# 16-head attention: the scores of a unit's eight heads from the two halves of the array's rows

### What is the reference?

```python
q = (query @ Wq + bq).reshape(B, Nq, H, D).transpose(0, 2, 1, 3)
k = (key_value @ Wk + bk).reshape(B, Nkv, H, D).transpose(0, 2, 1, 3)
v = (key_value @ Wv + bv).reshape(B, Nkv, H, D).transpose(0, 2, 1, 3)
attn = jnp.einsum('bhqd,bhkd->bhqk', q, k) * scale
attn = jnp.clip(attn, -CLAMP, CLAMP)            # layer 1 only
attn = softmax(attn, axis=-1)
x = jnp.einsum('bhqk,bhkd->bqhd', attn, v).reshape(B, Nq, Cq)
return x @ Wo + bo
```

### What does the change do?

Before, one matmul of a unit's scores used all 128 rows of the array with keys that are zero outside a head's 16 rows; the first matmul gave heads 0 to 3, the second heads 4 to 7. Now the first takes only rows 0 to 63 (the dimensions of heads 0 to 3) and the second rows 64 to 127 (heads 4 to 7). The two share one `kbd` of half the width: column block `a` holds head `a` in the upper rows and head `a + 4` in the lower. The mask for it, `in_half`, comes from one added reduction of the head mask. Number and columns of the matmuls stay (2 x 308 per unit), and so does the place of their results in PSUM.

```diff
     HG = 8
+    RG = 2
+    HR = HG // RG
...
-            kbd = k2.sb("kbd", [P, DC, NB, HG, KV])
+            kbd = k2.sb("kbd", [P, DC, NB, HR, KV])
+            in_half = k2.sb("in_half", [P, HR])
...
-                    for n in range(2):
-                        last = nc.tensor.matmul(score_ps[:, g % 2, n, 0:4 * KV], qT[:, t % 2, m, :],
-                                                kbd[:, m, t % NB, 4 * n:4 * n + 4, :], start=True, stop=True)
+                    for j in range(RG):
+                        rows = slice(j * P // RG, (j + 1) * P // RG)
+                        last = nc.tensor.matmul(score_ps[:, g % 2, j, 0:HR * KV], qT[rows, t % 2, m, :],
+                                                kbd[rows, m, t % NB, :, :], start=True, stop=True)
                     last.then_inc(scored, 1)
...
                 dve.wait_ge(kT_done, 2)
+                step.done(nc.vector.tensor_reduce(in_half[:, :], S.headmask[:, :].rearrange("p (j a) -> p a j", a=HR), AX.X, ALU.add))
                 for m in range(DC):
                     for b in range(NB):
                         step.done(nc.vector.tensor_tensor(
-                            kbd[:, m, b, :, :], kT[:, m, b * KV:(b + 1) * KV].unsqueeze(1).to_broadcast([P, HG, KV]),
-                            S.headmask[:, :].unsqueeze(2).to_broadcast([P, HG, KV]), ALU.mult))
+                            kbd[:, m, b, :, :], kT[:, m, b * KV:(b + 1) * KV].unsqueeze(1).to_broadcast([P, HR, KV]),
+                            in_half[:, :].unsqueeze(2).to_broadcast([P, HR, KV]), ALU.mult))
```

### Where does the old version spend its time?

One profiled execution on the slowest core, in us unless ns is written; L12 is line 12 of the kernel. 1 busy time (PEld: TensorE's weight loads), 2 busy tenths in 40 slices (PEclk: granted clock), 3 DMA queues, 4 the chain that ended last, 5 costly groups with the idle time before them and its releaser, 6 DMA issues. The chain is left out here.

```text
span 2213.5 us, 28483 instructions
## 1 busy us (share of the span) xinstructions
PE 1753.0 (79%) x9410; PEld 1084.6 (49%) x9411; DVE 1126.3 (51%) x1775; ACT 804.6 (36%) x1267; POOL 675.6 (31%) x474
## 2 busy tenths in 40 slices
PE   3757799999997796886489956993898998549990
PEld 1424344444445575445357645772343443438880
DVE  5785777676774675463522244556332443650002
ACT  4255344444444354663333323552010221622220
POOL 2311757789862200000011022000221442612215
PEclk9578899999998898898699986996899999659995
DMA  3000000000000000305411114004344885975433
GB/s 118 0 1 33 1 1 1 1 1 1 1 1 1 21 1 1 65 1 220 158 34 33 31 44 179 1 16 176 133 178 158 280 292 192 380 268 156 152 109 116
DMA packets 96935, 196.70 MB, mean 89 GB/s; under 512 B 19014, under 2 KB 59168, under 8 KB 96576
## 3 DMA queue, kind: packets, MB, share of 16 engines
q1 hardware_dynamic: 68704, 121.49, 14.8%
q0 software_dynamic: 21984, 73.55, 10.8%
q10 hardware_dynamic: 6144, 0.31, 0.2%
HBM read 131.61 MB, written 63.70 MB: 88 GB/s over the span
## 5 line engine op out<-in xcount | busy, mean ns | idle before, releaser
L1376 DVE TENSOR_REDUCE peak_l0nb<-aux_ps_l0nb 128x2 f32<-128x1024 f32 x123 | 149.8, 1218 | 102.5 <-PE aux_ps_l0nb L1128 102.5
L1297 ACT ACTIVATE probs_l0nb<-st_ps_l0nb 128x1024 f32<-128x1024 f32 x128 | 124.7, 1024 | 100.5 <-PE st_ps_l0nb L1159 100.5
L2842 PE MATMUL y_ps_l_up<-w_up_l3w,xT_l_up 128*128 x312 | 144.3, 607 | 6.6 <-issue 5.2
L2842 PE MATMUL y_ps_l_gate<-w_gate_l3g,xT_l_gate 128*128 x312 | 142.2, 600 | 0.4 <-ACT xT_l_gate L2861 0.4
L2842 PE MATMUL y_ps_l_down<-w_down_l3n,xT_l_down 128*128 x624 | 141.5, 380 | 0.0
L1172 PE MATMUL out_ps_l0nb<-probs_l0nb,v_l0nb 128*64 128x512 f32 x512 | 135.2, 618 | 0.0
L2533 POOL DMA_INDIRECT xb_l_gate<-xn_scratch,tokengate_l3w x39 | 37.1, 951 | 286.6 <-issue 195.5
L2842 PEld LDWEIGHTS y_ps_l_down<-w_down_l3n,xT_l_down 128*128 128x128 f32 x624 | 116.1, 191 | 14.3
L1395 DVE TENSOR_TENSOR total_l0nb<-probs_l0nb 128x1024 f32<-128x1024 f32 x64 | 110.8, 1733 | 4.4 <-ACT probs_l0nb L1297 4.4
L2886 DVE COPY yb_l_gate<-y_ps_l_gate 128x1024 f32<-128x1024 f32 x39 | 47.7, 1224 | 104.7 <-PE y_ps_l_gate L2842 104.7
L2533 POOL DMA_INDIRECT xb_l2nb<-xn_scratch,token_l2n x23 | 22.1, 960 | 252.1 <-PE xT_ps_l2nb L2596 126.5
(11 more groups left out here) (591 smaller groups left out, 3918.3 us busy)
## 6 DMA issues: line engine op xcount, KB each, us to landing
l_y_gate<-yb_l_gate SPq DMA_DIRECT2D x39, 512.0 KB, 3.2
l_y_up<-yb_l_up SPq DMA_DIRECT2D x39, 512.0 KB, 4.7
w_l2w<-L_ffn_w_dram SPq DMA_DIRECT2D x16, 1024.0 KB, 11.8
w_gate_l3g<-L_w_gateT_dram SPq DMA_DIRECT2D x8, 1024.0 KB, 14.6
w_up_l3w<-L_w_upT_dram SPq DMA_DIRECT2D x8, 1024.0 KB, 12.5
l_inter<-w_gate_l3g SPq DMA_DIRECT2D x16, 512.0 KB
w_down_l3n<-L_w_downT_dram SPq DMA_DIRECT2D x8, 1024.0 KB, 10.5
l_y_down<-yb_l_down SPq DMA_DIRECT2D x39, 128.0 KB, 1.7
```

The lines of the kernel that those rows point to most:

```text
L1297: nc.scalar.activation(probs[:, p % RING, :, :], st_ps[:, j, :, :], ACT.Exp, scale=DH ** -0.5)\
L1376: nc.vector.tensor_reduce(peak2[:, u % 2, r // 2, r % 2, :], row_banks(number)[0][:, :, :], AX.X, ALU.max).then_inc(aux_empty, 1)
L2842: last = nc.tensor.matmul(y_ps[:, r % 2, n * WIDE:(n + 1) * WIDE], xT[:, r % 2, c * P:(c + 1) * P], w[:, ds(e, 1), c, n * WIDE:(n + 1) * W ...
```

### How long did it take before?

| | |
|---|---|
| time, median of 3 | 2219.4 us (2217.41 to 2220.18) |
| the profiled execution: time, span | 2215.21 us, 2213.5 us |
| busy in the span | TensorE matmul 1753.0 us (79%), weight loads 1084.6 (49%), VectorE 1126.3 (51%), ScalarE 804.6 (36%), GpSimd 675.6 (31%) |
| granted TensorE clock, mean | 0.885 |
| score matmuls (both layers): first and last start | 738.1 and 1468.7 us |
| two records of a score matmul, one | 423 ns (median, 256 records) |

### What was expected?

TensorE was taken to set the pace in both 16-head attentions. Scores 33 us plus keys 4 made 37, less 3 for VectorE and worse-hidden weight loads gave 34 us saved: 2185 us, range 2178 to 2199.

### Did it help?

Change in run time: -0.62%.

The changed kernel takes 2204.6 us (median of 4, 2203.05 to 2206.46) against 2218.4 us before (median of 4; the 2219.4 above is that of the first 3): a ratio of 0.9938, with a 95% interval of 0.9921 to 0.9955. That is 13.8 us less (10.0 to 17.5 by the interval), not the 34 us that were forecast. The profiled executions had spans of 2203.1 and 2213.5 us.

What follows compares the result with a forecast made beforehand.

Steps and rivals of the forecast that it cites:

- the 34 us that were forecast: Whole kernel: 33 us from the scores and 4 from building the keys, less 3 us, predicted as 2185 us.
- TensorE sets the pace in both layers: In the two 16-head attentions: TensorE busy 18.41 of 20 us in the first, VectorE 16.15, nearly a second limit there.
- the 3 us taken off for VectorE and for weight loads hidden worse: Allowance against the 37 us gain: VectorE's 5.95 us per two units against TensorE's 6.33, and loads behind shorter passes.
- The two halves run at once: Score passes over 64 rows: alternating halves overlap almost fully; the rival, halves one after the other, gave about 2225 us.
- The scores fall from 1.04 to 0.52 us and all of it is off the path: Score products per unit on TensorE: 32 units in each of two layers, 64 x 0.52 = 33 us saved.
- The price: Cost of half-row passes from existing pairs: eight of 64 rows by 512 columns 1.92 us, four of 128 rows 1.98.
- Keys of half the width save 2 us a layer ahead of the first projection: Building block-diagonal keys: 4.50 us to 2.25, one small reduction added, about 2 us saved per layer, 4 in all.

### Why the forecast had the direction right and the size wrong

The main cause: a change of TensorE between matmuls of 128 rows and of 64 rows costs about 0.18 us on average, and the split put two such changes, 0.36 us or 23 us in all, into the 64 units. Splitting the rows took the four score passes of a unit from 1.04 to 0.52 us, as forecast, and the changes took 0.36 of that away again, 0.20 of it inside the scores (0.72 from start to start), 0.09 us before them and 0.07 us behind. The period of two units fell from 7.37 to 7.04 us, 0.165 us a unit, 10.6 us in the two layers instead of 33, and the kernel went from 2218.4 to 2204.6 us.

Point by point, by what was forecast:

- TensorE sets the pace in both layers: right. It is busy 18.41 of 20 us before and after, and both layers keep the period of 7.04 us although layer 3 has less work on VectorE. Of the 3 us taken off for VectorE and for weight loads hidden worse, VectorE needed none there; the loads needed far more, as the third point shows.
- The two halves run at once: right, also for passes as short as 308 columns. With the scores issued twice, the second four passes cost 0.52 us.
- The scores fall from 1.04 to 0.52 us and all of it is off the path, but for a share of those 3 us for loads hidden worse: wrong, the step that failed. The place was named, but the changes took 64 x 0.36 = 23 us. The price came from the feed-forward part of layer 1, where eight passes of 64 rows lasted 1.92 us from 931.16 to 933.08, close to the 1.98 us of four passes of 128 rows. The 1.98 is the length up to the end of the group's last record; from start to start it takes 1.91 us (933.08 to 934.99). That comparison hid the cost, for the groups alternate there and each pays for the changes at its ends. The weight loads of the kernel before, in that stretch:

```profile
931.16 0.30 PEld L1968 LDWEIGHTS rec_ps_l1na<-hid_l1na,wd_l1na 64*128 64x128 f32 x4 [0.76 <-issue]
931.70 0.19 PEld L1968 LDWEIGHTS rec_ps_l1na<-hid_l1na,wd_l1na 64*128 64x128 f32 x2 [0.24 <-issue]
932.12 0.19 PEld L1968 LDWEIGHTS rec_ps_l1na<-hid_l1na,wd_l1na 64*128 64x128 f32 x2 [0.24 <-issue]
933.08 0.30 PEld L1958 LDWEIGHTS hid_ps_l1na<-xnT,wd_l1na 128*128 128x128 f32 x2 [0.76 <-ACT hid_l1na L2016]
...
934.99 0.30 PEld L1968 LDWEIGHTS rec_ps_l1na<-hid_l1na,wd_l1na 64*128 64x128 f32 x4 [0.76 <-issue]
```

  In the middle the loads of one pair of half passes follow those of the last in 0.42 us (931.70 to 932.12). Four pairs make about 1.7 us, so 0.2 of the 1.92 was the changes already, and the first loads of each group come after 0.76 us of idle: at 931.16 and 934.99 with no engine named for it, at 933.08 with ScalarE. Over 1.92 us, beside a group that paid the same, it looked like nothing; 0.20 of the 0.72 us of two pairs of 308 columns is more than a quarter. And the old scores, between neighbours of 128 rows, paid none of it: in layer 1 their loads ran ahead of them.
- Keys of half the width save 2 us a layer ahead of the first projection: too large by the profiles, and near the measured time only by luck as far as they show. In the changed kernel the building fell from 4.50 to 3.33 and 3.72 us, with 0.15 for the added reduction, and 1.0 us was saved in both layers together. With the narrow keys alone, all matmuls on 128 rows, the kernel took 2213.5 us against 2218.2, 4.7 us (2.4 to 7.1) less. That is close to the 4 forecast, but its profile shows 1.1 us of it where the forecast put it, and the rest is not located.

That the change of rows costs, and not short passes overlapping badly, was shown in three ways. With both score matmuls on the same half, where nothing can overlap, the period of two units was 8.06 us against 7.37 on all 128 rows, 0.35 us a unit more, and the kernel took 2242.6 us. With the scores issued twice it took 2239.0 us, 34 more than the changed kernel, which is near 64 x 0.52 = 33 and not 64 x 0.72 = 46. With the scores of two units issued together, so that two units share the two changes, layer 3's period fell by 0.35 us to 6.69. Layer 1 kept 7.05, since there the values came to wait for VectorE, and its start grew longer, so the whole stayed at 2205.6 us.

The Trainium skill, in "TensorE: Matmul & The Clock Gate", Part 3 on packing small matmuls ("What overlaps and what doesn't"), says that weight loads overlap running matmuls only where the row groups differ. A half's rows are among those of a matmul on all rows, so by that rule a load into a half can't run under such a matmul, nor the other way round, and the trace agrees at both changes: the first loads begin with their own matmuls, after 0.17 and 0.42 us of idle. Between matmuls of the same rows the trace differs from the rule: in the kernel before, 128-row loads begin 0.11 us ahead of 128-row score matmuls, under the matmuls in front, and four passes on one and the same half took 1.23 us, 0.20 for the changes and 4 x 0.26 with no load showing; there the measurement decides.

In sum, the profiles show 10.6 us from the scores and 1.0 from the keys, 11.6 where 34 were forecast; this lies within the interval of the measured 13.8 us (10.0 to 17.5).

### What carries over to other kernels?

Splitting rows halved the time of the passes here, but the way into the split and the way out of it cost about 0.18 us each, however many passes stood between them. Count the changes of shape per loop turn against those passes before counting on half. When a price comes from a group elsewhere in the trace, take the spacing within the group and its edges apart, and look at what stands next to it there and here. A longer run of split passes, such as two units' scores together, pays for one way in and one way out only; that is a gain where the engine behind can keep up with the new order, as in layer 3 and not in layer 1.

### What was not expected of the hardware?

GpSimd's additions took longer while VectorE multiplied the keys. VectorE's first key instruction in layer 1 of the changed kernel, then one of GpSimd's additions beside the next ones, and three behind them:

```profile
731.65 0.58 DVE L1812 TENSOR_TENSOR kbd_L_xattna<-kT_L_xattna,in_half_L_xattna 128x308 f32<-128x308 f32 x1
```

```profile
732.77 0.96 POOL L1794 TENSOR_TENSOR x_res<-x_res,bo_L_xattna 128x256 f32<-128x256 f32 x1
...
735.52 2.09 POOL L1794 TENSOR_TENSOR x_res<-x_res,bo_L_xattna 128x256 f32<-128x256 f32 x3
```

Beside VectorE's multiplications of 616 columns, in the kernel before, an addition took longer still:

```profile
732.71 1.27 POOL L1788 TENSOR_TENSOR x_res<-x_res,bo_L_xattna 128x256 f32<-128x256 f32 x1
```

An addition took 0.96 us beside the narrow multiplications, 1.27 beside the wide ones and about 0.70 behind them. Of VectorE's four equal multiplications the first took 0.58 us and all four 3.33, so the other three about 0.9 each. GpSimd was adding beside the first one too, so no row shows what VectorE takes alone. No run took GpSimd's work away, so this is seen side by side and not shown as the cause of the smaller gain in the keys.
